# Weight pieces widened on ScalarE and scaled in place, and the last five quantisation steps beside the matrix stage

## The chip, the cores and the metric

The kernel runs on the eight cores of one Trainium2 chip. Every core executes the same program on two of the sixteen sequences; no core waits for another. The metric is the device time in microseconds of the slowest core.

## The reference

A sequence becomes 128 hidden columns of a state-space kernel plus one class token, so a core has T = 257 columns of width 1024. Four residual layers follow:

```python
h = h + attention(layernorm(h))       # 32 heads, causal, 1024 x 1024 weights wq wk wv wo
h = h + lowrank_ffn(layernorm(h))     # u1 1024->256, v1 256->2x2752, silu(g)*u, u2 ->256, v2 ->1024
h = h + layernorm(h) @ weight.T + bias                        # "wl"
h = h + mx_linear(silu(g) * u, w_down)    # g, u = mx_linear(layernorm(h), w_gate / w_up)
def mx_linear(x, w): return einsum('bsh,oh->bso', mx_qdq(x), mx_qdq(w))
```

`mx_qdq` works on groups of 32 neighbours: a power-of-two scale from the group's largest magnitude, division by it, rounding to an 8-bit float (3 mantissa bits, limited to +-240), and multiplication by the scale again. It is applied to the three large weights w_gate, w_up, w_down (8.5 million values in all) and to the activations.

## The kernel before

Everything stays in the core's memory; the weights stream in. The order on each engine is written out by hand. The stages, by the lines of their loops: the state-space part; `v` (8 blocks, value projection); `att` (16 groups g, where query and key units, scores, softmax and values of different groups overlap); `tail`; `wo` (8 blocks); `u1` (2); `ffn` (22 blocks); `v2` (8); `wl` (8); `end` (activations quantised); the matrix stage (22 blocks of gate and up, `mgate` and `mup`, then 8 of `down`).

**Quantised weights.** The three large weights are cut into 67 pieces of 128 rows by 1024 columns (every third of the last 24 has 704). A piece is loaded by SP into one of four slots (`xs`, `piece(p)` at L570). Its work is a software pipeline of *steps*, and a table, `piece_points`, says how many steps each block of each stage does: 11 in `v`, 16 in `att`, 2 in `tail`, 8 in `wo`, 2 in `u1`, 21 in `ffn`, 9 in `wl`. Step p does, on VectorE (L764 to L800): the group maxima of piece p (L285), the 8-bit limiting of piece p-2 (L281), a drain, the exponents of p (L267), a drain, the multiplication of piece p-2 by its scales (L786 or L793, from 8-bit float to bf16, one scale read for 32 values out of PSUM), and the scales of p into PSUM (L272). On POOL (`scale`, L674): scale, inverse, and the division of piece p (L687, a long product over the slot). SP loads piece p+2 when L281 has freed its slot.

**Turns.** A finished piece must be turned over: 16 pieces beside attention by DMA, from two buffers `dq`; the other 51 by eight transposes on TensorE (`turn`, L1460) into a PSUM bank that ScalarE copies out (`keep`, L1205). The plan gives `v` 7 turns, `wo` 8, `u1` 2, `ffn` 22, `v2` 2 and `end` 10.

**The order around it.** In a block of `ffn`, ScalarE does the silu of f (L1396) and `keep`; VectorE the product `act` (L1104) and a step; TensorE gate, up, a turn, and the `u2` product of f-2 (L1709). In a block of `wo` and `wl`, VectorE does a step and the residual (L1033), ScalarE a square (L1311), POOL adds two running sums for the layer norm (L702, L707) and then its part of the step. In `att`, VectorE does the head output (L1063 to L1073; L1064 reads two operands of SBUF), the maximum (L1052), and a step; TensorE's value product (L1634) waits for L1068. Gate, up and residual outputs use four PSUM banks in turn, so TensorE can be two blocks ahead. In the matrix stage VectorE multiplies `silu(gate)` with `up` (L1167) and, from block 4 on, quantises the results of earlier blocks (`act_quant`).

Of the kernel before, what the change touches and what calls it, by code (L numbers as in the profile page):

```python
# [20 lines left out]
P = 128  # L21
# [4 lines left out]
D = 1024  # L26
# [22 lines left out]
XS = 4  # L49
GU = 2 * NF - 1  # L50
# [60 lines left out]

def piece_points():
# [9 lines left out]
    for m in range(KD):  # L122
        put(("v", m), 1 + m % 2 if m < KD - 1 else 1)
# [18 lines left out]
ROUND_LAG = 2  # L142

PVB, QB = 6, 7
# [24 lines left out]
def turn_plan():  # L169

    plan, waiting, lately = {}, [], []
    for point in POINTS:
        count = PIECES if point == ("end",) else min(turns_most(point), len(waiting))
        if point == ("end",):
            waiting += lately + [p for p in range(PIECES) if not by_dma(p) and p + ROUND_LAG >= POINTS[point][0]]
# [15 lines left out]
def turn_bank(p):  # L191

    return QB if p in TURNS["end",] and pe_turns_before(p) % 2 else PVB
# [100 lines left out]
def tower(nc, io, out_d, mem):  # L294
# [66 lines left out]

    sq = sg
# [50 lines left out]
    size_p = ps[:, QB, 0:3 * (D // MG)].rearrange("p (n g) -> p n g", n=3)  # L413
# [32 lines left out]
    def squares_done(n, m):  # L446
# [9 lines left out]
             "z_copied", "q_max", "q_scales", "q_scaled", "q_limited", "q_done", "q_turned", "q_copied", "v_ones",  # L456
             "y_turned", "y_quant", "yq_turned", "yq_copied", "m_cls", "c_turned", "c_read", "c_quant", "c_back",
# [4 lines left out]
    dma_turned = [mem.sem(f"dma_turned{n}") for n in range(2)]  # L462
# [50 lines left out]
    def turned(p):  # L513

        if not by_dma(p):
            order = [q for point in POINTS for q in TURNS[point]]
            return sem["q_turned"], order.index(p) + 1
        return dma_turned[p % 2], 16 * sum(1 for q in range(p % 2, p + 1, 2) if by_dma(q))

    def place(p):  # L520
# [6 lines left out]
        return parts + [wd[:, f + whole:f + whole + 1, P * m:P * m + more]] if more else parts  # L527

# [31 lines left out]
    def _(sp):  # L560
# [15 lines left out]
        def turn(p):  # L576
# [4 lines left out]
            sp.dma_start_transpose(wgu[:, m], dq[:, p % 2]).then_inc(dma_turned[p % 2], 16)  # L581
# [6 lines left out]
        for i, point in enumerate(POINTS):  # L588
            for p in steps_at(*point):
                if p >= ROUND_LAG:  # L590
                    if p - ROUND_LAG + XS < PIECES:
                        piece(p - ROUND_LAG + XS)
# [13 lines left out]
    def _(pool):  # L606
# [67 lines left out]
        def scale(p):  # L674
# [4 lines left out]
            if p >= 3:  # L679

                pool.wait_ge(sem["q_done"], p - 2)
# [57 lines left out]
        for f in range(NF):  # L739
            steps("ffn", f)  # L740
        for m in range(KD):
            add_block(2, m)
# [5 lines left out]
        steps("end")  # L748

        for f in range(NF):  # L750
            n = block_rows(f)
            pool.wait_ge(*emptied(U["mup", f]))
            pool.tensor_copy(acls[0:n, f:f + 1], a_blk[0:n, f % 8, CLS:CLS + 1]).then_inc(sem["m_cls"], 1)  # L753


    @block.vector
    def _(v):
# [6 lines left out]
        def steps(*point):  # L764


            for p in steps_at(*point):
                old = p - ROUND_LAG
# [5 lines left out]
                if old >= 0:  # L774
                    n = piece_of(old)[0]
                    v.wait_ge(sem["q_scaled"], old + 1)
                    limited(v, q8[:, old % 2, 0:n], xs[:, old % XS, 0:n]).then_inc(sem["q_limited"], 1)
                v.drain()  # L778
                if p < PIECES:
                    exponent_of(v, amax).then_inc(sem["q_max"], 1)  # L780
                    v.drain()
                if old >= 0 and by_dma(old):
                    if by_dma(old - 2):

                        v.wait_ge(*turned(old - 2))
                    v.tensor_tensor(by_group(dq[:, old % 2, 0:n]), by_group(q8[:, old % 2, 0:n]),  # L786
                                    per_group(size_p[:, old % 3, 0:n // MG]), ALU.mult).then_inc(sem["q_done"], 1)
                elif old >= 0:
                    at = 0
                    for out in place(old):  # L790
                        k, width = out.shape[1:]
                        x, g = q8[:, old % 2, at:at + k * width], size_p[:, old % 3, at // MG:(at + k * width) // MG]
# [1127 lines left out]
```

## Time and profile before

| | us |
|---|---|
| median of three runs (574.55 to 577.08) | 574.82 |
| the profiled execution, slowest core | 573.51 |
| span of that core's instructions (core 2) | 572.0 |
| VectorE busy, TensorE busy, POOL busy, ScalarE busy (core 2) | 450.1, 453.6, 266.7, 183.0 |

The profile is that of one execution, on core 2. A row of the timeline gives start and length in us, engine, line, operation, output and input with their shapes, and in brackets how long the engine had been idle before it and who released it. Rows of one engine can overlap by up to a tenth, as an instruction starts while the one before drains. "PEclk" is TensorE's granted clock as a share of full speed (2.4 GHz; half of it is 1.2 GHz).

### The profile page before, as it was taken

The numbers are of one execution on the slowest core, as the hardware profiler recorded it, in microseconds if no ns is written. First come the engines' busy times: TensorE is split into PE (matmuls) and PEld (weight loads), VectorE is DVE, ScalarE is ACT, GpSimd is POOL, SyncE is SP. The second block draws the span as 40 slices with busy tenths as digits, with TensorE's granted clock in tenths as the row PEclk, the third lists the DMA queues.
The fourth block names the chain that finished last, engine by engine and source line by source line (L and its number), as shares of the span: only waits on it lengthen the run. The fifth ranks groups of instructions, "written<-read, shape, count | busy, mean of one in ns | idle before, by whom it ended". The sixth has DMA issues, their size and how long they took to land.

```text
span 572.0 us, 10393 instructions; the slowest of 8 cores (563.9 to 572.0 us)
## 1 busy us (share of the span) xinstructions
PE 453.6 (79%) x3054; PEld 374.8 (66%) x3054; DVE 450.1 (79%) x840; ACT 183.0 (32%) x396; POOL 266.7 (47%) x344
## 2 busy tenths in 40 slices
PE   0158769988999998876977999896798257989877
PEld 0146658877888887765855777684686235878745
DVE  4988769997588889998989699899389877377741
ACT  3745321443333333331321444342210107122210
POOL 3759913664544444543984465556635820000000
PEclk9977777888888889988998899998899875899989
DMA  6500001668566776753861467875626000000001
GB/s 160 193 0 2 3 1 37 204 238 269 156 184 186 183 185 185 183 134 112 286 226 41 143 211 247 237 237 189 221 68 203 2 1 1 2 2 1 2 19 56
DMA packets 37685, 71.62 MB, mean 125 GB/s; under 512 B 19968, under 2 KB 21248, under 8 KB 37632
## 3 DMA queue, kind: packets, MB, share of 16 engines
q1 hardware_dynamic: 37632, 70.98, 40.9%
q8 instruction: 26, 0.43, 0.3%
q14 instruction: 27, 0.22, 0.1%
HBM read 65.72 MB, written 1.05 MB: 117 GB/s over the span
## 4 chain that ended last, share of the span: by engine, by line
PE 37%; DVE 22%; DVEq 16%; issue 10%; DMA 6%; ACT 5%; POOL 3%; SPq 0%; ACTq 0%; POOLq 0%
PE ps L1493 20%; DVEq L778 7%; DMA quant<-wd 5%; PE ps L1812 4%; DVE quant L281 4%; DVE quant L285 4%; PE ps L1610 2%; DVEq L1066 2%; PE ps L1473 2%; PE ps L1634 2%; DVE quant L267 1%; DVEq L1062 1%; PE ps L1558 1%; POOL mx_weights L549 1%; DVE hT_t L1033 1%
## 5 line engine op out<-in xcount | busy, mean ns | idle before, releaser
L687 POOL TENSOR_TENSOR quant<-quant 128x1024 f32<-128x1024 f32 (+1 forms) x67 | 123.8, 1847 | 10.2 <-POOL quant L276 0.4
L1493 PE MATMUL ps<-yT_t,ring 128*128 128x257 f32 x416 | 105.8, 414 | 2.4 <-DVE hT_t L1033 2.4
L1493 PEld LDWEIGHTS ps<-yT_t,ring 128*128 128x128 f32 x416 | 85.3, 210 | 17.1 <-issue 3.8
L272 POOL TENSOR_SCALAR quant<-quant 128x32 int32<-128x32 int32 (+1 forms) x67 | 21.8, 326 | 125.0 <-DVE quant L267 123.9
L285 DVE TENSOR_REDUCE quant<-quant 128x32 f32<-128x1024 f32 (+1 forms) x67 | 78.6, 1173 | 1.9 <-DMA quant<-wd 1.0
L793 DVE TENSOR_TENSOR mx_weights<-quant,ps 128x1024 bf16<-128x1024 fp8e4 (+2 forms) x59 | 60.1, 1030 | 4.7
L1493 PE MATMUL ps<-pz,ring 128*128 128x257 f32 (+1 forms) x208 | 55.0, 406 | 10.4 <-DVE pz L1097 4.6
L281 DVE TENSOR_SCALAR quant<-quant 128x1024 fp8e4<-128x1024 f32 (+3 forms) x81 | 61.0, 754 | 2.6 <-POOL quant L687 1.3
L1493 PE MATMUL ps<-mx_weights,ring 128*128 128x257 f32 x224 | 59.8, 427 | 1.3 <-DVE mx_weights L996 1.3
L1493 PEld LDWEIGHTS ps<-pz,ring 128*128 128x128 f32 (+1 forms) x208 | 40.4, 201 | 22.0 <-issue 15.9
L1493 PEld LDWEIGHTS ps<-mx_weights,ring 128*128 128x128 f32 x224 | 47.0, 215 | 9.3 <-issue 1.7
L1493 PE MATMUL ps<-pz,mx_weights 128*128 128x257 bf16 (+1 forms) x352 | 43.2, 280 | 4.8 <-DVE yT_t L1167 3.4
L1473 PE MATMUL ps<-identb_t,mx_weights 128*128 128x128 bf16 (+1 forms) x392 | 36.1, 242 | 10.0 <-ACT mx_weights L1211 7.3
L1473 PEld LDWEIGHTS ps<-identb_t,mx_weights 128*128 128x128 bf16 (+1 forms) x392 | 29.2, 108 | 19.6 <-issue 14.8
L1493 PEld LDWEIGHTS ps<-pz,mx_weights 128*128 128x128 bf16 (+1 forms) x352 | 34.7, 100 | 11.1 <-issue 5.9
L1519 PE MATMUL ps<-ident_t,mx_weights 128*128 128x128 f32 x48 | 11.5, 425 | 35.2 <-DVE mx_weights L874 27.0
L753 POOL COPY acls_t<-yT_t 128x1 f32<-128x1 f32 (+1 forms) x22 | 4.0, 183 | 71.9 <-DVE yT_t L1167 71.3
L1211 ACT ACTIVATE mx_weights<-ps 128x1024 bf16<-128x1024 bf16 x27 | 27.5, 1019 | 18.6 <-PE ps L1473 18.6
L1519 PEld LDWEIGHTS ps<-ident_t,mx_weights 128*128 128x128 f32 x48 | 9.3, 222 | 36.8 <-issue 36.8
L1311 ACT ACTIVATE work<-hT_t 128x257 f32<-128x257 f32 x24 | 10.0, 418 | 72.1 <-DVE hT_t L1033 68.7
L549 POOL TENSOR_TENSOR mx_weights<-mx_weights 128x2048 f32<-128x2048 f32 x8 | 30.8, 3879 | 0.0
L1214 ACT ACTIVATE mx_weights<-ps 128x1024 bf16<-128x1024 bf16 (+1 forms) x24 | 21.7, 916 | 27.1 <-PE ps L1473 26.9
(254 smaller groups left out, 844.9 us busy)
## 6 DMA issues: line engine op xcount, KB each, us to landing
quant<-wgu SPq DMA_DIRECT2D x43, 512.0 KB, 3.8
quant<-wd SPq DMA_DIRECT2D x16, 512.0 KB, 4.6
ring<-v SPq DMA_DIRECT2D x12, 512.0 KB, 5.6
ring<-wv SPq DMA_DIRECT2D x8, 512.0 KB, 12.6
ring<-wq SPq DMA_DIRECT2D x8, 512.0 KB, 4.4
ring<-wk SPq DMA_DIRECT2D x8, 512.0 KB, 4.5
ring<-wo SPq DMA_DIRECT2D x8, 512.0 KB, 4.1
ring<-wl SPq DMA_DIRECT2D x8, 512.0 KB, 5.2
```

Of the source, the lines that this page charges most:

```text
L272: return v.tensor_scalar(scale.bitcast(I32), amax.bitcast(I32), float(EXP_TINY), float(-(7 << 23)), ALU.max, ALU.add)
L281: return v.tensor_scalar(q8, x, 240.0, -240.0, ALU.min, ALU.max, saturate=False)
L285: return v.tensor_reduce(amax, x, AX.X, ALU.max, apply_absolute_value=True)
L549: return engine.tensor_tensor(slots_[c % len(slots_)].rearrange("p h (k m) -> p h k m", k=8), p1[:, :, :, None].to_broadcast((P, HC, 8, 16 ...
L687: pool.tensor_tensor(x, x, per_group(inverse), ALU.mult).then_inc(sem["q_scaled"], 1)
L778: v.drain()
L793: last = v.tensor_tensor(out.rearrange("p k (g e) -> p k g e", e=MG), x.rearrange("p (k g e) -> p k g e", k=k, e=MG), g.rearrange("p (k g) ...
L1211: last = a.activation(wgu[:, m], bank, ACT.Copy)
L1214: last = a.activation(wd[:, f:f + whole, P * m:P * m + P], bank[:, 0:whole], ACT.Copy)
L1473: last = pe.transpose(bank[0:n, k], source, identb[:])
L1493: last = pe.matmul(unit_bank(kind, m)[0:rows_, 0:T], lhs(k), rhs(k), start=k == ks[0], stop=k == ks[-1])
L1812: last = pe.matmul(unit_bank("down", m)[:, 0:T], wd[0:n, f, P * m:P * m + P], aqT[0:n, f, 0:T], start=f == 0, stop=f == NF - 1)
```

## The change

A step becomes three deep. VectorE still limits piece p-2 (now "mid") and, in the place of the old scale computation, writes each scale as a *pair* of bf16 values into one 32-bit word of PSUM (the power-of-two scale's bits times 1 + 2^-16). ScalarE (new function `widen`) copies the 8-bit values of p-2 to bf16, straight to where they belong (the weight itself, or one of now three `dq` buffers). VectorE multiplies piece p-3 there, in place, both operands bf16, two values by one pair. The second drain of a step is gone; so is a wait of POOL for `q_done`.

The plan of steps moves: `v` does 9, `att` 16, `tail` 2, `wo` 8, `u1` 2, `ffn` 21, `v2` 1, `wl` 6 (none in its last two blocks), `end` 0, and the first five blocks of the matrix stage one each, after L1167 on VectorE. The last two pieces, 65 and 66, are loaded when the activations have been quantised. Turns: `v` 4, `wo` 8, `u1` 2, `ffn` 22, `v2` 2, `end` 8 (with bank 5 beside bank 6), and one each in blocks 2 to 6 of the matrix stage. In `end` only the second activation transpose now waits for the copies of the turns.

```diff
-ROUND_LAG = 2
+CLIP_LAG, ROUND_LAG = 2, 3
+PAIRED = 1.0 + 2.0**-16
+DQ = 3;  LATE_STEPS = 5;  LATE = (PIECES - 2, PIECES - 1)
...
-        put(("v", m), 1 + m % 2 if m < KD - 1 else 1)
+        put(("v", m), 2 if m == 3 else 1)
...
-    put(("v2",), 0)
+    put(("v2",), 1)
     for m in range(KD):
-        put(("wl", m), 1 if m else 2)
-    put(("end",), PIECES + ROUND_LAG)
+        put(("wl", m), 1 if m < 6 else 0)
+    put(("end",), 0)
+    for f in range(7):
+        put(("mx", f), 1 if f < LATE_STEPS else 0)
...
     # SP
+            if point == ("mx", 0):
+                sp.wait_ge(sem["y_quant"], NB)
+                for p in LATE:
+                    piece(p)
             for p in steps_at(*point):
+                if 0 <= p - CLIP_LAG:
+                    if p - CLIP_LAG + XS < LATE[0]:
+                        piece(p - CLIP_LAG + XS)
...
     # VectorE, steps()
-                if old >= 0:
-                    n = piece_of(old)[0]
-                    v.wait_ge(sem["q_scaled"], old + 1)
-                    limited(v, q8[:, old % 2, 0:n], xs[:, old % XS, 0:n]).then_inc(sem["q_limited"], 1)
+                if 0 <= mid < PIECES:
+                    n = piece_of(mid)[0]
+                    v.wait_ge(sem["q_scaled"], mid + 1)
+                    if mid >= 2:
+                        v.wait_ge(sem["q_wide"], mid - 1)
+                    limited(v, q8[:, mid % 2, 0:n], xs[:, mid % XS, 0:n]).then_inc(sem["q_limited"], 1)
+                    v.tensor_scalar(size_p[:, mid % 3, 0:n // MG], qsc[:, mid % 3, 1, 0:n // MG].bitcast(I32), PAIRED, None,
+                                    ALU.mult)
                 v.drain()
                 if p < PIECES:
                     exponent_of(v, amax).then_inc(sem["q_max"], 1)
-                    v.drain()
-                if old >= 0 and by_dma(old):
...
-                    v.tensor_tensor(by_group(dq[:, old % 2, 0:n]), by_group(q8[:, old % 2, 0:n]),
-                                    per_group(size_p[:, old % 3, 0:n // MG]), ALU.mult).then_inc(sem["q_done"], 1)
...
+                if old >= 0:
+                    v.wait_ge(sem["q_wide"], old + 1)
+                    for out, at, k, width in parts_of(old):
+                        out = out.rearrange("p k (g e two) -> p k g e two", e=MG // 2, two=2)
+                        g = size_p[:, old % 3, at // MG:(at + k * width) // MG].bitcast(BF16)
+                        g = g.rearrange("p (k g two) -> p k g two", k=k, two=2)
+                        last = v.tensor_tensor(out, out, g[:, :, :, None, :].to_broadcast((P, k, width // MG, MG // 2, 2)),
+                                               ALU.mult)
                     last.then_inc(sem["q_done"], 1)
-                if p < PIECES:
-                    scale_of(v, amax, size_p[:, p % 3, 0:w // MG])
...
     # ScalarE: called after heads_T in att, before square in wo and wl, after turns in v, u1, ffn, v2, mx
+        def widen(*point):
+            for p in steps_at(*point):
+                mid = p - CLIP_LAG
+                if not 0 <= mid < PIECES:
+                    continue
+                a.wait_ge(sem["q_limited"], mid + 1)
+                if by_dma(mid) and by_dma(mid - DQ):
+                    a.wait_ge(*turned(mid - DQ))
+                for out, at, k, width in parts_of(mid):
+                    last = a.activation(out, q8[:, mid % 2, at:at + k * width].rearrange("p (k m) -> p k m", k=k), ACT.Copy)
+                last.then_inc(sem["q_wide"], 1)
...
     # matrix stage: VectorE after act_block(f), POOL after its copy, ScalarE after silu(f), TensorE after gate and up of f
+            if f < LATE_STEPS:
+                steps("mx", f)
...
+            if ("mx", f) in POINTS:
+                turns("mx", f)
+                widen("mx", f)
...
     # TensorE, end
-        pe.wait_ge(sem["q_copied"], pe_turns_before(PIECES))
...
             pe.wait_ge(sem["y_quant"], b + 1)
+            if b:
+                pe.wait_ge(sem["q_copied"], turns_until(("end",)))
```

## Rows read from the trace of the kernel before

**Rows 1.** Cores: span and mean granted TensorE clock.
```profile
core 0: 569.2 us, clock 0.913
...
core 2: 572.0 us, clock 0.879
```

**Rows 2.** Stretches of core 2: length, busy per engine, PEclk, DMA share, GB/s.
```profile
137.80:211.40 73.60, 73.60 (x386) 65.25 (x386) 57.58 (x109) 25.50 (x69) 36.58 (x42) 0.81 0.71 184
211.40:260.00 48.60, 38.70 (x234) 33.65 (x233) 44.04 (x83) 15.96 (x46) 22.40 (x26) 0.95 0.63 168
...
421.00:470.80 49.80, 30.60 (x136) 23.99 (x135) 42.42 (x73) 3.35 (x8) 27.65 (x34) 0.88 0.25 78
```

**Rows 3.** Groups by shape, whole span: busy us, mean ns | idle before.
```profile
L793 DVE TENSOR_TENSOR mx_weights<-quant,ps 128x1024 bf16<-128x1024 fp8e4 x43 | 52.5, 1221 | 4.0
...
L1214 ACT ACTIVATE mx_weights<-ps 128x1024 bf16<-128x1024 bf16 x16 | 16.3, 1023 | 12.8 <-PE ps L1473 12.6
```

**Rows 4.** Timeline, TensorE in v, three blocks.
```profile
105.56 0.70 PE L1473 MATMUL ps<-identb_t,mx_weights 128*128 128x128 bf16 x8
106.09 4.46 PE L1493 MATMUL ps<-mx_weights,ring 128*128 128x257 f32 x16
...
111.43 4.46 PE L1493 MATMUL ps<-mx_weights,ring 128*128 128x257 f32 x16
...
119.44 4.46 PE L1493 MATMUL ps<-mx_weights,ring 128*128 128x257 f32 x16
```

**Rows 5.** Timeline, attention: VectorE, POOL, TensorE of one group; L1064 of the last.
```profile
235.83 1.22 DVE L786 TENSOR_TENSOR quant<-quant,ps 128x1024 bf16<-128x1024 fp8e4 x1 [0.16 <-issue]
...
237.31 1.48 DVE L1064 TENSOR_TENSOR mx_weights<-mx_weights 128x128 f32<-128x128 f32 x1
...
236.73 1.91 POOL L687 TENSOR_TENSOR quant<-quant 128x1024 f32<-128x1024 f32 x1
...
239.38 1.05 PE L1634 MATMUL ps<-mx_weights 128*128 128x33 f32 x8 [0.67 <-DVE mx_weights L1068]
...
261.52 0.28 DVE L1064 TENSOR_TENSOR mx_weights<-mx_weights 128x128 f32<-128x128 f32 x1
```

**Rows 6.** Timeline, ffn: VectorE, POOL and ScalarE around two steps.
```profile
378.48 1.28 DVE L281 TENSOR_SCALAR quant<-quant 128x1024 fp8e4<-128x1024 f32 x1
...
381.35 0.47 DVE L1104 SCALAR_TENSOR_TENSOR work<-ps,b_t,work 128x257 f32<-128x257 f32 x1
...
382.87 0.69 DVE L281 TENSOR_SCALAR quant<-quant 128x1024 fp8e4<-128x1024 f32 x1
...
377.30 1.91 POOL L687 TENSOR_TENSOR quant<-quant 128x1024 f32<-128x1024 f32 x1
...
380.16 0.48 ACT L1396 ACTIVATE work<-ps,b_t 128x257 f32<-128x257 f32 x1 [0.82 <-PE ps L1493]
```

**Rows 7.** Timeline, wl: VectorE's first step and one residual, POOL.
```profile
421.10 0.89 DVE L285 TENSOR_REDUCE quant<-quant 128x22 f32<-128x704 f32 x1 [0.16 <-issue]
...
447.14 1.53 DVE L1033 SCALAR_TENSOR_TENSOR hT_t<-work,bias_t,hT_t 128x257 f32<-128x257 f32 x1
...
446.47 1.91 POOL L687 TENSOR_TENSOR quant<-quant 128x1024 f32<-128x1024 f32 x1
...
458.45 0.92 POOL L707 TENSOR_TENSOR ln_t<-ln_t,work 128x257 f32<-128x257 f32 x1
```

**Rows 8.** Timeline, end: VectorE's last product, TensorE's first activation transpose.
```profile
479.91 2.36 DVE L1142 TENSOR_TENSOR quant<-quant 128x1024 bf16<-128x1024 fp8e4 x2
...
483.04 1.86 PE L1755 MATMUL ps<-identb_t,quant 128*128 128x128 bf16 x16 [1.42 <-ACT mx_weights L1216]
```

**Rows 9.** Timeline, matrix stage: TensorE's blocks 0 to 4, block 8, first act_quant.
```profile
486.43 10.57 PE L1493 MATMUL ps<-pz,mx_weights 128*128 128x257 bf16 x80 [1.42 <-ACT pz L1419]
...
503.10 0.39 PE L1787 MATMUL ps<-identb_t,quant 128*128 128x128 bf16 x4
...
497.54 0.69 DVE L285 TENSOR_REDUCE quant<-ps 128x16 f32<-128x512 f32 x1
```

More of the change, by code:

```diff
@@ L49 @@
 XS = 4
+DQ = 3
 GU = 2 * NF - 1
@@ L174, in turn_plan @@
         if point == ("end",):
-            waiting += lately + [p for p in range(PIECES) if not by_dma(p) and p + ROUND_LAG >= POINTS[point][0]]
+            waiting, lately = waiting + lately, []
         plan[point] = waiting[:count]
@@ L191, in turn_bank, with turns_until @@
 def turn_bank(p):
-    return QB if p in TURNS["end",] and pe_turns_before(p) % 2 else PVB
+    return SQS_BANK if p in TURNS["end",] and pe_turns_before(p) % 2 else PVB
+def turns_until(point):
+    order = list(POINTS)
+    return sum(len(TURNS[q]) for q in order[:order.index(point) + 1])
 def turn_bank_free(p):
@@ L360, in tower @@
     sg, at = view(work, 0, [2, T])
+    dq_third, _ = view(work, at, [D], BF16)
+    y_scales, _ = view(work, 0, [NB, 3, D // MG])
+    DQS = (dq[:, 0], dq[:, 1], dq_third)
     sq = sg
@@ L461, in tower @@
     x_in = [mem.sem(f"x_in{n}") for n in range(XS)]
-    dma_turned = [mem.sem(f"dma_turned{n}") for n in range(2)]
+    dma_turned = [mem.sem(f"dma_turned{n}") for n in range(DQ)]
     out_sem = [mem.sem(f"out{n}") for n in range(4)]
@@ L517, in turned @@
             return sem["q_turned"], order.index(p) + 1
-        return dma_turned[p % 2], 16 * sum(1 for q in range(p % 2, p + 1, 2) if by_dma(q))
+        return dma_turned[p % DQ], 16 * sum(1 for q in range(p % DQ, p + 1, DQ) if by_dma(q))
     def place(p):
@@ L527, in place, with parts_of @@
         return parts + [wd[:, f + whole:f + whole + 1, P * m:P * m + more]] if more else parts
+    def parts_of(p):
+        at = 0
+        for out in ([DQS[p % DQ].rearrange("p (k m) -> p k m", k=KD)] if by_dma(p) else place(p)):
+            k, width = out.shape[1:]
+            yield out, at, k, width
+            at += k * width
     def load_chunk(queue, n):
@@ L740, in _ @@
             steps("ffn", f)
+        steps("v2")
         for m in range(KD):
@@ L747, in _ @@
         centre(3)
-        steps("end")
         for f in range(NF):
@@ L767, in steps @@
             for p in steps_at(*point):
-                old = p - ROUND_LAG
+                mid, old = p - CLIP_LAG, p - ROUND_LAG
                 if p < PIECES:
@@ L1097, in _ @@
             v.tensor_tensor(pT[:, m], unit_bank("u1", m)[:, 0:T], r, ALU.mult).then_inc(sem["unit_dve"], 1)
+        v.wait_ge(*turned(max(q for q in range(2, PIECES, DQ) if by_dma(q))))
         for f in range(NF):
@@ L1106, in _ @@
             steps("ffn", f)
+        steps("v2")
         with_norm("v2", B2, 2)
         with_norm("wl", BL, 3)
-        steps("end")
         def mx_quant(*jobs, rstd=None):
@@ L1190, in _ @@
             act_block(f)
+            if f < LATE_STEPS:
+                steps("mx", f)
             if f >= 4 and f % 4 < 2:
@@ L1342, in _ @@
             turns("v", m)
+            widen("v", m)
         value_rows(KD - 1)
@@ L1385, in _ @@
                 heads_T(g - 4)
+            if g < GROUPS:
+                widen("att", g)
+            elif g < GROUPS + 2:
+                widen("tail", g - GROUPS)
         for m in range(KD):
+            widen("wo", m)
             square(1, m)
@@ L1390, in _ @@
             turns("u1", m)
+            widen("u1", m)
         for f in range(NF):
@@ L1398, in _ @@
             turns("ffn", f)
+            widen("ffn", f)
         a.wait_ge(sem["act_used"], NF)
@@ L1404, in _ @@
         turns("v2")
+        widen("v2")
         for m in range(KD):
+            widen("wl", m)
             square(3, m)
             turns("wl", m)
+        widen("end")
         turns("end")
@@ L1822, in _ @@
                 product(kind, f, n, lambda k: wgu[:, blk, k, first:first + n], lambda k: yqT[:, k], range(KD))
+            if ("mx", f) in POINTS:
+                turns("mx", f)
             if f >= 4 and f % 4 == 0:
```

55 lines of the change are left out of this document (24 added, 31 removed).

## The prediction

> **What bounds it now.** I read the cores first [rows 1]: core 2 is the slowest, and two kinds of core differ in clock. The table of stretches says when [rows 2]: from 137.8 to 211.4 us core 2 has TensorE busy all the time at a granted 0.81, a mixture of its two levels; from 211.4 on the clock is 0.95 and TensorE has idle time. So in `v` and early `att` TensorE sets the pace on this core, later VectorE does, and in `wl` VectorE by far (TensorE 30.6 us busy of 49.8). Then I read the chain of waits for the places, and the timelines of those places engine by engine. The reader should see that VectorE is rarely alone: where its instruction reads long operands of SBUF it stands until POOL's L687 is through. L281 took 1.28 us when L687 ran from 377.30 to 379.21, and 0.69 otherwise [rows 6]; L1064 took 1.48 against 0.28 [rows 5]; L1033 took 1.53 and ended 0.29 after L687 [rows 7]. A VectorE instruction made shorter just ahead of such a stand gains nothing.
>
> **What one step costs.** The multiplication takes 1.22 us for 1024 values [rows 3]. No row has two 16-bit operands. Bounds: 1.22 (no gain), and 0.69, the time of L281 for 1024 values when it stands for nobody [rows 6]. I take 0.69, since both operands are dense pairs, and keep both. The removed drain gives 0.17 (L786 starts that much after its predecessor's end). The pair instruction stands for the old scale instruction one for one, but between L281 and the exponents, so it adds 0.10 to any loop that goes L281, exponents, POOL, L281. Widening: the nearest row is ScalarE's 1.02 for 1024 bf16 values [rows 3].
>
> A page speaks against the 0.69: the Trainium skill, "VectorE: DVE Perf Modes", section on the perf-mode tier table, lists `tensor_tensor` with any PSUM operand at one value per cycle; the scale pair lies in PSUM. By it the multiplication stays at 1.22, and the sum would be that of rival 2.
>
> **v: -3.7.** TensorE-bound on core 2. A lone turn adds 0.53 between two units (105.56 to 106.09 us) [rows 4]; a block with two turns lasts 8.01 (111.43 to 119.44) against 5.34 with one, since the second waits for ScalarE's copy: 3.2 extra. Now three single and two double, then two single and one double: 0.53 + 3.2 = 3.7. ScalarE's new copy fits: a block gives it about 3.9 us of work in 4.8.
>
> **att: -3.9.** While the clock is 0.81, nothing: TensorE is the bound. In the later groups (seven until 258, of which I count six, as the stage begins 3.7 earlier) TensorE waits 0.67 per group for L1068 [rows 5]. L1068 is late as L1064 stands until L687 ends. With 0.53 and 0.17 off, L1064 would start at about 236.6, just ahead of L687 at 236.73, and take 0.28. Then TensorE sets the pace: 6 x 0.67 = 4.0, less a little: -3.9. If it comes behind L687, 0. The widening stands after the exponentials and ends some 0.6 us before ScalarE's next unit copy is due; without that cover it would delay the unit by what is lacking.
>
> **wo: -1.0.** POOL works without a gap here, 4.57 per block over its last five, of which up to 0.45 is standing for VectorE. Bounds -2.3 and 0. **u1 and v2: +0.2.** Two steps less 0.2 each on the way to `pT`; in `v2` the one step is hidden on VectorE by its 2.2 us of idle time before the first residual, but POOL's part (2.75) delays its running sums by 0.6.
>
> **ffn: +1.6.** Here a new wait comes. ScalarE now does silu(f), keep(f), widen(f), and widen waits for L281 of step f, which follows L1104 of f. So silu(f+1) comes after it. The loop is L1104 to maxima 0.39, maxima to L281 1.13 (from 381.35 to 382.87 in all) [rows 6], L281 0.69, hand-over 0.10, widen and silu 1.40 (1.02 + 0.48, overlapped by 0.1), hand-over 0.11: 3.82. POOL's loop is about as long: L281's end, pair and exponents 0.19, POOL's end 3.15 later, and 0.55 of L281: 3.89; before, 3.79. With the 704 pieces three steps take 11.44 against 11.22. Six steps on full pieces by 0.09 and five cycles by 0.22: +1.6. The gain of 0.7 per step on VectorE is thus lost to these two loops; TensorE, 3.1 to 3.25 per block, is not the bound. The DMAs are as many as before and each has two steps' time as before. Bounds: -2 (neither loop quite closes) and +5.
>
> **wl: -8.7.** Nine steps become six. I follow POOL: it adds two sums after residual m (1.35), then does 2.75 of scaling, and L1033 of m+1 stands until L687 ends, so a block lasts 4.4, or 3.9 with a short piece, whatever the multiplication costs. From 421.1 [rows 7]: residuals at 426.2, 429.5, 433.4, 437.7, 442.0, 446.0, then 447 and 448 with no step. POOL's last sum ends at 451.5 instead of 459.4, and the layer norm needs another 0.8 less, as the residual of block 7 is then long done: -8.7. Bounds -11 (VectorE's own 3.9 per block) and -5.
>
> **end: -1.7.** VectorE's 11.5 us of quantising stay the bound. But the first activation transpose need not wait for the copies of ten turns: its data is there at 481.1, the second's at 482.3, and it started at 483.04 [rows 8]. With the order of copies kept, the first matrix product comes at 484.7 instead of 486.43 [rows 9].
>
> **Matrix stage: +7.0.** The five steps hang on each other through three engines. L1167(f) 0.42, maxima 1.13, L281 0.69 (standing for L687 in two steps), widen 1.0, silu(f+1) 0.45, hand-overs 0.4: up to 4 us per block in f = 0, 1, less later, where TensorE alone needs 2.1 (10.57 for five) [rows 9]. TensorE can go two blocks ahead, no further, and its five turns (0.9 each) use one bank, so each waits for ScalarE's copy of the one before. Followed through, block 7 ends 24 us after the stage's start instead of 16.7 (486.43 to 503.10) [rows 9], and act_quant(0), 11.1 us after it now (497.54), starts at 17.8. TensorE and VectorE are balanced from there to block 21 (waits of about 1 us in four blocks), so the shift stays. Bounds +4 (TensorE's turns alone, 4.5) and +12. Loads of 65 and 66 have 8 us from the end of the quantising; behind them on SP are the output stores, 50 us away, and behind POOL's two scalings its one-column copies, needed at block 8.
>
> **The sum.** -3.7 - 3.9 - 1.0 + 0.2 + 1.6 - 8.7 - 1.7 + 7.0 = -10.2. The profiled execution took 573.5 (span 572.0), 1.3 below the median of the runs; 573.5 - 10.2 = 563.3, and the median 564.5.
>
> **Rivals.**
> 1. *ScalarE's order binds harder in ffn* (slower). If TensorE's turn of f is so late that keep(f) runs after L281 rather than before it, it enters the loop: 3.82 + 0.92 = 4.74 per block against 3.66 on average now, 21 x 1.1 = 23 us, less the 1.6 counted: 586. For it: ScalarE loses its lead of a block over VectorE. Against: keep ended 0.4 to 0.6 before L281's end in the blocks of the timeline. It decides from 0.57 per block on (all other terms give 12). Full or in part, 0.12.
> 2. *The multiplication stays at 1.22, or L1064 still comes behind L687.* Attention gains nothing; `wl` and `ffn` hardly care. 564.5 + 4 = 568.5. For it: the margin is about 0.1 us, and no row shows the rate. 0.30.
> 3. *The late steps cost twice.* If ScalarE's and POOL's waits in the matrix stage add up instead of overlapping, or a denser TensorE is granted less clock, so that the stage costs 12 and attention gives nothing: 573.5, no change. 0.15.
> 4. *The clock is kinder.* Core 0, at full clock in attention [rows 1], gains 0.67 in 16 groups, not six; if the slow cores were granted as much: 564.5 - 7 = 557. For it nothing but core 0. 0.08.
>
> **Numbers.** The forecast has 0.35, its own range 560 to 567. The range of 555 to 575 takes in rivals 2 and 4, and most of 3. Half a per cent, 2.9 us, is about what a measurement of this kernel can tell from no change. Faster: forecast, rivals 2 and 4, and a little of 3: 0.75. Same: most of 3 and some of 1: 0.14. Slower: 0.11.
>
> **What would show it.** A multiplication row near 0.69 us, or 1.22. L1064 at 0.28 in attention. Silu in ffn released by L281 through the copy, and blocks near 3.8. In `wl`, L1033 still ending with L687, and POOL's last sum about 8 us sooner after the stage's start. Block 7 of the matrix stage about 24 us after its start. Wrong if ScalarE's queue holds TensorE in attention, which I have put at nothing, or if the 0.81 stretch on cores 2 to 5 moves.

## The result, and the profile after

The changed kernel took 561.76 us (median of four executions, 555.13 to 568.28) beside 575.95 for the kernel before; the ratio is 0.9653, 95% interval 0.9595 to 0.9712. A second set gave 0.9664 (0.9606 to 0.9722). The median lies between two kinds of execution: two of the four had all cores above a mean clock of 0.91 (555.13 and 556.61), two had a pair of cores at 0.84 to 0.88 (566.92 and 568.28), and the ratio is of the first kind.

The profiled execution took 555.13. By cores, as in [rows 1]:

```profile
core 2: 547.7 us, clock 0.924
...
core 6: 553.4 us, clock 0.926
```

Core 2, which was the slowest before at a clock of 0.879, is 24.3 us shorter and no longer the slowest. No core has the granted 0.81 in attention that core 2 had in [rows 2]. So a stage is compared twice below: on core 2, which lost that clock, and on full-clock cores (before: the median of cores 0, 1, 6 and 7; after: of all eight). The stages are cut at the first product of `v`, the first and the last value product of attention, the last residual of `wo`, the last product of `u1` (`pT`, L1097), the last `act` of ffn, the last residual of `v2`, the first matrix product, and the product `silu(gate)` times `up` of block 21 ("act block 21").

| stage, us | forecast | core 2 | full clock, before -> after |
|---|---|---|---|
| `v` to the first value product | -3.7 | -7.7 | 62.6 -> 61.3: -1.3 |
| attention | -3.9 | -18.2 | 104.5 -> 88.4: -16.1 |
| tail and `wo` | -1.0 | -2.4 | 36.6 -> 34.9: -1.7 |
| `u1` and `v2` | +0.2 | +0.4 | 31.8 -> 32.0: +0.2 |
| ffn | +1.6 | +1.3 | 81.2 -> 82.6: +1.4 |
| `wl`, its layer norm, `end` | -10.4 | -5.8 | 77.2 -> 70.8: -6.4 |
| matrix stage to block 21 | +7.0 | +7.0 | 53.7 -> 60.7: +7.0 |
| down product to the end | 0 | +2.0 | 32.3 -> 33.7: +1.4 |

The new multiplication, by the groups of core 2 (after the bar: busy us, mean ns, idle before), stands against 1221 ns in [rows 3]:

```profile
L1261 ACT ACTIVATE mx_weights<-quant 128x1024 bf16<-128x1024 fp8e4 x43 | 45.4, 1056 | 59.1 <-DVE quant L297 59.0
...
L823 DVE TENSOR_TENSOR mx_weights<-mx_weights,ps 128x1024 bf16<-128x1024 bf16 x43 | 29.5, 686 | 2.8 <-ACT mx_weights L1261 2.5
```

One group of attention after, core 2 (the lines of before are in [rows 5]: the product L1064 is now L1089, POOL's division L687 is L717, the value product L1634 is L1693):

```profile
215.27 0.69 DVE L823 TENSOR_TENSOR work<-work,ps 128x1024 bf16<-128x1024 bf16 x1
...
216.13 0.28 DVE L1089 TENSOR_TENSOR mx_weights<-mx_weights 128x128 f32<-128x128 f32 x1
216.34 1.91 POOL L717 TENSOR_TENSOR quant<-quant 128x1024 f32<-128x1024 f32 x1
...
218.18 1.05 PE L1693 MATMUL ps<-mx_weights 128*128 128x33 f32 x8
```

The product starts 0.21 us ahead of the division and takes 0.28; TensorE's wait of 0.67 is gone. The last three groups have no query or key unit. Before, VectorE sets them, 6.89 us each (the value products of the last two, core 0):

```profile
245.43 1.05 PE L1634 MATMUL ps<-mx_weights 128*128 128x33 f32 x8 [1.92 <-DVE mx_weights L1068]
...
252.33 1.05 PE L1634 MATMUL ps<-mx_weights 128*128 128x33 f32 x8 [2.66 <-DVE mx_weights L1068]
```

After, on core 2, they follow the one at 218.18 by 4.93, 5.57 and 4.69 us:

```profile
223.11 1.05 PE L1693 MATMUL ps<-mx_weights 128*128 128x33 f32 x8 [0.49 <-DVE mx_weights L1093]
...
228.68 1.05 PE L1693 MATMUL ps<-mx_weights 128*128 128x33 f32 x8 [0.60 <-ACT mx_weights L1405]
...
233.37 1.05 PE L1693 MATMUL ps<-mx_weights 128*128 128x33 f32 x8 [0.84 <-ACT mx_weights L1405]
```

Two windows, core 0 of before over its attention and core 2 of after over its own (length, busy per engine, PEclk, DMA share, GB/s), show who sets the pace: TensorE is busy 84% of the first and 96% of the second.

```profile
147.81:252.33 104.52, 87.98 (x548) 77.86 (x547) 94.62 (x179) 35.21 (x101) 52.11 (x60) 0.98 0.71 185
```

```profile
144.94:233.37 88.43, 84.99 (x547) 76.68 (x547) 68.69 (x180) 50.46 (x116) 50.14 (x60) 1.00 0.81 214
```

In `v`, where I expected 3.7, TensorE now waits for ScalarE, and ScalarE for VectorE:

```profile
107.71 1.06 ACT L1261 ACTIVATE mx_weights<-quant 128x1024 bf16<-128x1024 fp8e4 x1 [2.76 <-DVE quant L297]
...
110.69 0.41 PE L1639 MATMUL ps<-ident_t,mx_weights 128*128 128x128 f32 x2 [1.00 <-ACT mx_weights L1380]
...
111.53 1.06 ACT L1261 ACTIVATE mx_weights<-quant 128x1024 bf16<-128x1024 fp8e4 x1 [0.99 <-DVE quant L297]
...
115.42 1.01 PE L1532 MATMUL ps<-identb_t,mx_weights 128*128 128x128 bf16 x8 [3.65 <-ACT mx_weights L1242]
116.22 5.62 PE L1552 MATMUL ps<-mx_weights,ring 128*128 128x257 f32 x16
```

The widening stands 2.76 us for the limiting (L297) with ScalarE's value copies behind it. The second wait shown is for ScalarE's copy of the turn before (L1242). Behind it the granted clock is 0.50 up to about 120.1 us, so TensorE's next 16 products take 5.62 us instead of the 3.65 that 16 such products took at 106.04.

At the end of `wl` the residuals are done early and POOL is not:

```profile
423.07 0.49 DVE L1058 SCALAR_TENSOR_TENSOR hT_t<-work,bias_t,hT_t 128x257 f32<-128x257 f32 x1
...
424.25 1.91 POOL L717 TENSOR_TENSOR quant<-quant 128x1024 f32<-128x1024 f32 x1
426.12 0.72 POOL L732 TENSOR_TENSOR ln_t<-ln_t,hT_t 128x257 f32<-128x257 f32 x1
426.80 0.64 POOL L737 TENSOR_TENSOR ln_t<-ln_t,work 128x257 f32<-128x257 f32 x1
...
426.99 1.20 PE L1563 MATMUL ps<-ln_t,ones_t 128*128 128x257 f32 x2 [7.22 <-POOL ln_t L732]
```

And in ffn and in the matrix stage the silu (L1448, L1502) waits in ScalarE's queue behind the widening of the block before, which waits for L297; VectorE's product (L1130, L1196) follows:

```profile
339.94 0.68 DVE L297 TENSOR_SCALAR quant<-quant 128x1024 fp8e4<-128x1024 f32 x1
...
340.72 1.06 ACT L1261 ACTIVATE mx_weights<-quant 128x1024 bf16<-128x1024 fp8e4 x1 [1.43 <-DVE quant L297]
...
341.68 0.46 ACT L1448 ACTIVATE work<-ps,b_t 128x257 f32<-128x257 f32 x1
...
342.31 0.49 DVE L1130 SCALAR_TENSOR_TENSOR work<-ps,b_t,work 128x257 f32<-128x257 f32 x1 [0.72 <-PE ps L1768]
...
459.13 0.88 ACT L1261 ACTIVATE mx_weights<-quant 128x640 bf16<-128x640 fp8e4 x2 [3.56 <-DVE quant L297]
...
459.92 0.37 ACT L1502 ACTIVATE work<-ps 128x257 f32<-128x257 f32 x1
...
460.39 0.43 DVE L1196 TENSOR_TENSOR yT_t<-ps,work 128x257 f32<-128x257 f32 x1 [0.39 <-ACT work L1502]
...
476.18 0.39 PE L1849 MATMUL ps<-identb_t,quant 128*128 128x128 bf16 x4
```

The last row is the transpose of the first quantised block, 22.97 us after the first matrix product (453.21); before it was 16.67 [rows 9].

### The profile page after: what moved, and what is told of

It is laid out like the page before. It is cut to its first block, busy times and chain, and to the rows that moved or that the text cites. A ratio compares the mean times of both kernels' runs of the same rounds, so it can differ in the third digit from the quotient of the medians.

```text
span 553.4 us, 10542 instructions; the slowest of 8 cores (546.8 to 553.4 us)
## 1 busy us (share of the span) xinstructions
PE 429.0 (78%) x3054; PEld 356.0 (64%) x3054; DVE 402.0 (73%) x840; ACT 244.9 (44%) x471; POOL 266.7 (48%) x344
## 4 chain that ended last, share of the span: by engine, by line
PE 35%; DVE 22%; DVEq 14%; issue 14%; ACT 7%; DMA 4%; POOL 4%; SPq 0%; ACTq 0%; POOLq 0%
PE ps L1552 16%; DVEq L814 8%; PE ps L1874 4%; DVE quant L297 4%; DMA quant<-wgu 3%; PE ps L1693 3%; PE ps L1669 2%; DVE quant L301 2%; POOL quant L717 1%; ACT work L1448 1%; PE ps L1617 1%; POOL ln_t L737 1%; PE ps L1680 1%; PE ps L1618 1%; PE ps L1532 1%
## 5 line engine op out<-in xcount | busy, mean ns | idle before, releaser
L717 POOL TENSOR_TENSOR quant<-quant 128x1024 f32<-128x1024 f32 (+1 forms) x67 | 123.9, 1849 | 10.0 <-POOL quant L292 0.2
L1552 PE MATMUL ps<-yT_t,ring 128*128 128x257 f32 x416 | 94.0, 381 | 1.5 <-POOL yT_t L743 1.5
L1261 ACT ACTIVATE mx_weights<-quant 128x1024 bf16<-128x1024 fp8e4 (+2 forms) x59 | 52.5, 902 | 76.7 <-DVE quant L297 76.7
L1552 PEld LDWEIGHTS ps<-yT_t,ring 128*128 128x128 f32 x416 | 77.8, 191 | 12.4 <-issue 1.9
L297 DVE TENSOR_SCALAR quant<-quant 128x1024 fp8e4<-128x1024 f32 (+3 forms) x81 | 64.9, 802 | 4.2 <-POOL quant L717 2.6
L1552 PE MATMUL ps<-pz,ring 128*128 128x257 f32 (+1 forms) x208 | 52.7, 401 | 8.3 <-DVE pz L1122 5.6
L1552 PE MATMUL ps<-mx_weights,ring 128*128 128x257 f32 x224 | 56.5, 409 | 1.0 <-DVE mx_weights L1021 1.0
L1552 PEld LDWEIGHTS ps<-pz,ring 128*128 128x128 f32 (+1 forms) x208 | 40.9, 199 | 16.0 <-issue 9.3
L1552 PEld LDWEIGHTS ps<-mx_weights,ring 128*128 128x128 f32 x224 | 45.0, 206 | 8.5 <-issue 1.6
L1532 PE MATMUL ps<-identb_t,mx_weights 128*128 128x128 bf16 (+1 forms) x392 | 32.7, 226 | 23.0 <-ACT mx_weights L1242 14.6
L1532 PEld LDWEIGHTS ps<-identb_t,mx_weights 128*128 128x128 bf16 (+1 forms) x392 | 25.9, 101 | 35.3 <-issue 32.5
L1552 PEld LDWEIGHTS ps<-pz,mx_weights 128*128 128x128 bf16 (+1 forms) x352 | 34.9, 102 | 12.0 <-issue 6.2
L1578 PE MATMUL ps<-ident_t,mx_weights 128*128 128x128 f32 x48 | 10.0, 379 | 36.9 <-DVE mx_weights L899 26.8
L823 DVE TENSOR_TENSOR mx_weights<-mx_weights,ps 128x1024 bf16<-128x1024 bf16 (+2 forms) x59 | 34.2, 590 | 2.5 <-ACT mx_weights L1261 2.1
L1242 ACT ACTIVATE mx_weights<-ps 128x1024 bf16<-128x1024 bf16 x27 | 27.4, 1015 | 4.6 <-PE ps L1532 4.6
```

The lines of the kernel that those rows point to most:

```text
L297: return v.tensor_scalar(q8, x, 240.0, -240.0, ALU.min, ALU.max, saturate=False)
L717: pool.tensor_tensor(x, x, per_group(inverse), ALU.mult).then_inc(sem["q_scaled"], 1)
L823: last = v.tensor_tensor(out, out, g[:, :, :, None, :].to_broadcast((P, k, width // MG, MG // 2, 2)), ALU.mult)
L1242: last = a.activation(wgu[:, m], bank, ACT.Copy)
L1261: last = a.activation(out, q8[:, mid % 2, at:at + k * width].rearrange("p (k m) -> p k m", k=k), ACT.Copy)
L1532: last = pe.transpose(bank[0:n, k], source, identb[:])
```

## The experiments

Stage times are those of full-clock cores unless said otherwise. The first run shows that a ratio is good to about 1%; that is too coarse to tell most of the single edits below from the changed kernel (0.9653), so each is judged by the stage that it was aimed at. The diffs are shortened.

**The kernel before, once more** (no edit).

> The kernel before, once more, to see which of its times are its own. Theory A (the clock level of 0.81 on cores 2 to 5 between 90 and 214 us belonged to that one execution): no core shows it again, an attention group takes 6.89 us on every core, as on core 0, and the slowest core's span is 564 to 569 us. Theory B (the kernel earns that level): cores 2 to 5, or others, show it again in the same stretch with groups of 7.2 us, and the span is near 572 us. Either way the ratio to the kernel before is 1.00.

Against itself: 578.85 us, ratio 1.0107 (1.0053 to 1.0161). Its cores:

```profile
core 0: 577.8 us, clock 0.858
...
core 3: 563.1 us, clock 0.920
```

Now cores 0, 1, 6 and 7 took 57.6 us for the first eight groups, 7.2 each, and cores 2 to 5 took 55.1 to 55.6: the pattern of the first execution turned round. Theory A falls. Of theory B the sign came, on other cores and with a longest span of 578.2 us instead of 572. Which cores are lowered belongs to the execution; that this kernel earns the level is not shown, since the changed kernel is met by it as well (below).

**The changed kernel, once more** (no edit).

> The changed kernel once more, beside the others, to see which of its times are its own. Theory A (the clock of 0.81 comes to any kernel and takes attention back to TensorE's pace): cores at full clock end at 544 to 554 us, cores with the lower clock at 560 to 566, where an attention group takes 7.2 us as in the kernel before. Rival (the change itself has freed the clock): no core shows it.

557.39 us (554.59 to 569.23), ratio 0.9664. In the profiled execution no core was lowered, all stages repeat within 0.3 us of the first set's medians, and the spans are 545.9 to 554.0; in two of the six executions a pair of cores ended at 562.3 to 567.5. That the change frees the clock is not so: kernels with all of its widening had the lowered pairs, as the plan without late steps below, and as the run with POOL's last scaling moved, where cores 2, 3, 6 and 7 took 57.64 us for eight groups, 7.21 each.

**The multiplication at the old rate.** ScalarE still widens, and the multiplication reads the 8-bit values (piece 62 apart); what is computed stays the same. The added wait is VectorE's for its own multiplication of the step before, which still reads the buffer.

```diff
+                    if mid >= 2:
+                        v.wait_ge(sem["q_done"], mid - 1)
...
-                        last = v.tensor_tensor(out, out, g[:, :, :, None, :].to_broadcast((P, k, width // MG, MG // 2, 2)),
+                        x = q8[:, old % 2, at:at + k * width].rearrange("p (k g e two) -> p k g e two", k=k, e=MG // 2, two=2)
+                        x = out if old == LATE[0] - ROUND_LAG else x
+                        last = v.tensor_tensor(out, x, g[:, :, :, None, :].to_broadcast((P, k, width // MG, MG // 2, 2)),
```

> The changed kernel, but the multiplication reads the 8-bit values instead of the widened ones; ScalarE still widens, and its result is overwritten. Theory A (the 16-bit rate is worth far more than its own 0.53 us, as it brings the heads' product of two SBUF operands in front of POOL's division): the multiplication takes 1.22 us, that product stands until the division ends (1.4 us instead of 0.28), a group of attention takes 6.9 to 7.0 us instead of 6.11, its last three 6.9 instead of 5.1, attention is 14 to 17 us longer, and the whole 16 to 22 us: back at the kernel before or above it. Rival (the gain of attention comes from the removed drain or from the clock; VectorE has slack): 0.53 us per step hidden, the whole 0 to 6 us longer than the changed kernel, ratio to before 0.965 to 0.975.

578.15 us, ratio 1.0035 (0.9986 to 1.0083); the profiled execution 570.24, 15.1 above the changed kernel's. Attention 104.1 us (+15.7), `wo` +1.75, `v2` +1.25, the down product -1.65, every other stage of the table within 0.4. One group:

```profile
206.32 1.22 DVE L827 TENSOR_TENSOR work<-quant,ps 128x1024 bf16<-128x1024 fp8e4 x1
...
207.39 1.91 POOL L717 TENSOR_TENSOR quant<-quant 128x1024 f32<-128x1024 f32 x1
...
207.71 1.74 DVE L1093 TENSOR_TENSOR mx_weights<-mx_weights 128x128 f32<-128x128 f32 x1
...
210.04 1.05 PE L1697 MATMUL ps<-mx_weights 128*128 128x33 f32 x8 [0.69 <-DVE mx_weights L1097]
```

The product falls 0.32 us behind the division and stands to its end; the wait of TensorE is back: theory A holds. With the slow rate the whole change is worth nothing that can be measured.

**Three drains, then eight, ahead of the heads' product.**

```diff
                 steps("att", g)
+                for _ in range(3):
+                    v.drain()
```

> The changed kernel with three drains on VectorE behind each step of attention, 0.3 to 0.5 us of nothing just ahead of the heads' product. Theory A (the product with two SBUF operands must start before POOL's division, which it now does by 0.2 us): it falls behind the division and stands, 1.4 to 1.9 us instead of 0.28; the value product of TensorE comes 0.7 to 0.9 us later; a group takes 6.8 to 7.0 us instead of 6.11 and one of the last three 6.8 instead of 5.06: attention 13 to 16 us longer for less than 8 us of drains. Rival (VectorE has about 1.1 us of slack in a group, so that 0.5 us is hidden): the first twelve groups stay at 6.11, the last three take 0.5 more each: 1 to 2 us.

Ratio 0.9711 (0.9631 to 0.979); attention 90.9 us, +2.5. Eleven of the first twelve groups take what they took before (6.11), as the rival has it, and the last three take 1.1 more together. In the remaining one the product fell 0.47 us behind the division and took 1.59, and the group took 7.47: theory A, once. That makes the 2.5. Timeline of one of the eleven groups, and below it the same with eight drains:

```profile
201.23 0.28 DVE L1089 TENSOR_TENSOR mx_weights<-mx_weights 128x128 f32<-128x128 f32 x1
201.25 2.04 POOL L717 TENSOR_TENSOR quant<-quant 128x1024 f32<-128x1024 f32 x1
```

```profile
200.91 1.91 POOL L717 TENSOR_TENSOR quant<-quant 128x1024 f32<-128x1024 f32 x1
...
201.09 1.88 DVE L1089 TENSOR_TENSOR mx_weights<-mx_weights 128x128 f32<-128x128 f32 x1
...
203.56 1.05 PE L1695 MATMUL ps<-mx_weights 128*128 128x33 f32 x8 [0.69 <-DVE mx_weights L1093]
```

Three drains left the product 0.02 us in front, and this time POOL stood a little (2.04 instead of 1.91). So I took eight.

> As with three drains, which moved the heads' product by 0.20 us only and left it 0.02 us in front of POOL's division, but eight drains (some 0.8 us by the 0.1 us each that the three took). Theory A (a threshold: once behind the division the product stands to its end): 1.5 to 1.9 us instead of 0.28 in every group, the first twelve groups 6.8 to 7.1 us instead of 6.15 with three drains, attention 12 to 17 us longer than the changed kernel. Rival (a smooth cost): five drains more than three cost as much again as the three did, attention 4 to 5 us longer than the changed kernel.

Ratio 0.9932 (0.9891 to 0.9974); attention 102.7 us, +14.3 against +2.5 with three. It is a threshold: started 0.02 us ahead the product takes 0.28, started 0.18 behind it takes 1.6 us more, in thirteen groups. A group of the first twelve then takes 7.0 us on average instead of 6.1.

**The late steps back before the matrix stage.**

```diff
-LATE_STEPS = 5
+LATE_STEPS = 0
...
-        put(("v", m), 2 if m == 3 else 1)
+        put(("v", m), 1 + m % 2 if m < KD - 1 else 1)
...
-        put(("wl", m), 1 if m < 6 else 0)
+        put(("wl", m), 1 if m else 2)
```

> The changed kernel with its last five steps back before the matrix stage: the plan of the kernel before (11 steps in the value projection, 9 in wl), and one in the stage behind the low-rank network. Theory A (from the traces of both: the late steps save 4.6 us per step in wl and cost 7.0 in the matrix stage, some 4 at the layer norm behind wl and 1.5 in the down product): wl +11.5, value projection +3, matrix stage -7, layer norm to first product -4 to -5.5, down -1.5: the whole within 3 us of the changed kernel, ratio to before 0.962 to 0.973. Rival (the late steps carry the gain, as by the terms on record: -8.7 and -3.7 against +7.0): 5 to 8 us longer than the changed kernel, ratio 0.974 to 0.98.

574.79 us (574.44 to 575.18; every execution has two or more cores at 570 us or above). The cores at full clock in attention (2 to 7) end at 552.2 to 556.2, some 5 us behind the changed kernel: `v` +8.2, attention +1.2, ffn +0.5, `wl` +5.5, last residual to first product -3.5, matrix stage -6.5, down -1.0. The size is at the lower end of the rival's and the place is in neither: the move of the late steps pays in `v`, where on core 3 TensorE waits 1.55 and 2.93 us for ScalarE's value copies and 2.80 and 2.15 for the copy that a second turn needs. Outside `v` this plan is 2.9 us shorter, so there the move loses. This execution also has both clocks; the first eight groups of cores 0 and 3, one window each:

```profile
155.30:212.90 57.60, 57.60 (x313) 51.47 (x312) 36.25 (x96) 28.07 (x63) 28.80 (x34) 0.81 0.69 187
```

```profile
155.30:204.10 48.80, 48.80 (x312) 44.27 (x312) 36.92 (x96) 27.70 (x63) 27.91 (x34) 1.00 0.85 218
```

At 0.81 a group takes 7.21 us, exactly as on core 2 of the kernel before: there the change gives nothing. At 1.00 it takes 6.11.

**POOL's last scaling behind the running sums.**

```diff
             add_block(3, m)
-            steps("wl", m)
+            if m != 5:
+                steps("wl", m)
+        steps("wl", 5)
```

> The changed kernel with one edit in POOL's order: the scaling of the last step in wl (2.75 us) stands behind the last running sums instead of in front of them. Theory A (that scaling alone keeps TensorE's column means waiting: residual 7 is done at 423.6 us, the sums end at 427.4): the means start 2.5 to 2.9 us sooner and everything behind them, ratio to before 0.960. Rival (the scaling now collides with VectorE's statistics, or the means wait for another): 0 to 1 us gained, or a loss of up to 1.5.

Ratio 0.9624 (0.955 to 0.9698). From the last residual to the first matrix product 26.8 us instead of 29.5:

```profile
427.88 0.48 DVE L1060 SCALAR_TENSOR_TENSOR hT_t<-work,bias_t,hT_t 128x257 f32<-128x257 f32 x1
...
428.92 0.63 POOL L737 TENSOR_TENSOR ln_t<-ln_t,work 128x257 f32<-128x257 f32 x1
429.10 1.20 PE L1565 MATMUL ps<-ln_t,ones_t 128*128 128x257 f32 x2 [6.66 <-POOL ln_t L732]
...
430.48 1.91 POOL L717 TENSOR_TENSOR quant<-quant 128x1024 f32<-128x1024 f32 x1
```

Theory A holds: the scaling alone held the column means.

**The widening behind the next silu**, in ffn and (the same edit) in the matrix stage.

```diff
-            turns("ffn", f)
-            widen("ffn", f)
+            if f:
+                widen("ffn", f - 1)
+            turns("ffn", f)
+        widen("ffn", NF - 1)
```

> The changed kernel with ScalarE's widening of block f put behind the silu of block f+1, in the low-rank network and in the matrix stage. Theory A (in the matrix stage the widening holds back the next silu, as the trace shows: silu 1 starts when the widening of block 0 ends; in the low-rank network POOL's loop of 3.89 us is the longer one): matrix stage to block 7 23.5 instead of 25.6 us, low-rank network unchanged within 0.5 us. Rival (ScalarE's order sets the low-rank network too, as the term on record had it with 3.82 us): 1.5 us less there as well. Second rival (the matrix stage is held by the turns in one bank or by VectorE's own work): no change.

Ratio 0.9593 (0.9493 to 0.9693). Matrix stage to act block 7 23.5 us instead of 25.6, ffn 80.9 instead of 82.6. In the matrix stage silu 1 (L1504) now comes first and VectorE is not kept:

```profile
459.99 0.39 ACT L1504 ACTIVATE work<-ps 128x257 f32<-128x257 f32 x1 [3.05 <-PE ps L1555]
...
460.50 0.88 ACT L1261 ACTIVATE mx_weights<-quant 128x640 bf16<-128x640 fp8e4 x2
...
461.28 0.42 DVE L1196 TENSOR_TENSOR yT_t<-ps,work 128x257 f32<-128x257 f32 x1
```

Theory A holds for the matrix stage, its rival for ffn: there ScalarE's order sets the pace.

**The pair behind the exponents.**

```diff
-                    v.tensor_scalar(size_p[:, mid % 3, 0:n // MG], ..., PAIRED, None, ALU.mult)
                 v.drain()
                 if p < PIECES:
                     exponent_of(v, amax).then_inc(sem["q_max"], 1)
+                if 0 <= mid < PIECES:
+                    v.tensor_scalar(size_p[:, mid % 3, 0:n // MG], ..., PAIRED, None, ALU.mult)
```

> The changed kernel with the pair instruction (0.1 us) behind the exponents instead of in front of them, so that POOL gets the exponents sooner. Theory A (POOL's loop sets the low-rank network, and the pair lies in it): 0.10 us per step, 1.5 to 2 us less there, 0.3 to 0.6 in wl; attention unchanged, as TensorE sets it. Rival (ScalarE's order sets the network): 0 to 0.3 us.

Ratio 0.9639 (0.9574 to 0.9705); ffn 82.4 (-0.2), `wl` 40.9 (-0.4). Theory A falls for ffn. POOL's loop seems to lie just behind ScalarE's: in the combination below, which has both edits, ffn takes 79.2, 1.7 less than with the widening moved alone. The two edits without the others were not run.

**The widening of `v` one block later.**

```diff
             turns("v", m)
-            widen("v", m)
+            if m:
+                widen("v", m - 1)
         value_rows(KD - 1)
+        widen("v", KD - 1)
```

> The changed kernel with ScalarE's widening in the value projection put one block later (behind the turns of block m+1). Theory A (ScalarE's copy of the values waits in its queue behind a widening, which waits for VectorE's limiting; so TensorE stood 1.00 us for it at 110.7 and part of the 3.65 us at 115.4): the stretch from the first value product to the first output of attention is 2 to 4 us shorter than 61.3. Rival (the two turns in one block alone cost it, through the one bank): less than 0.5 us.

Ratio 0.96 (0.9517 to 0.9684). `v` to the first value product took 55.9 to 58.5 us instead of 61.3. So the widening's place in ScalarE's queue made the wait. Part was given back later: on five of the six full-clock cores the last seven groups took 42.3 us instead of 39.6. The window from 215 to 230 us of core 0, here and (second) in the changed kernel, shows a lower clock: here TensorE waited 1.52 us at 216.2 and was then granted 0.50 from about 218.5 to 225.4 us.

```profile
215.00:230.00 15.00, 12.79 (x69) 11.42 (x69) 11.35 (x28) 7.04 (x18) 6.98 (x9) 0.77 0.78 193
```

```profile
215.00:230.00 15.00, 12.41 (x88) 11.14 (x87) 12.55 (x34) 8.33 (x21) 9.04 (x10) 1.00 0.83 212
```

**The edits together**: POOL's order, both silu orders, the pair, and at most one turn in a block of `v`.

```diff
-    return PIECES if point == ("end",) else {"v": 2, "v2": 3}.get(point[0], 1)
+    return PIECES if point == ("end",) else {"v2": 3}.get(point[0], 1)
```

> Four edits of the changed kernel together: POOL's last scaling in wl behind the running sums, the widening behind the next silu, the pair behind the exponents, and at most one turn in a block of the value projection (the second turn of block 5 waited 3.65 us for ScalarE's copy of the first, at 111.8 us of the trace). Theory A (four separate stretches of the chain): -2.7 at the layer norm, -2 in the matrix stage, -2 in the low-rank network, -4 to -5 in the value projection, in all -10 to -12, the slowest core at full clock 541 to 543 us instead of 553, ratio to before 0.945. Rival (the turns pushed out of the value projection come back in wo and in front of the activation transposes, and the gains don't add): -5, ratio 0.955.

```profile
core 0: 538.5 us, clock 0.920
...
core 7: 533.0 us, clock 0.931
```

All eight cores are at full clock in this execution, 540.14 us, the shortest here. Against the changed kernel: `v` -5.7, ffn -3.4, last residual to first product -3.1, matrix stage -2.2. The gains add. In `v` one turn a block does as much as moving the widening: the wait needed both the widening ahead of a copy and a second turn behind that copy. But the median of its eight executions is 556.94 (540.14 to 558.94) beside 576.21 for the kernel before, and hardly below the 557.39 of the changed kernel's second set: in six of them two to four cores end at 553.3 to 557.3 us with a mean clock below 0.89. Lowered cores of the changed kernel end at 561.8 to 567.5, so they gain as well; but the changed kernel had such cores in two of four and two of six executions. Whether the edits bring the lower clock more often is open.

> The four edits together and the widening of the value projection one block later. With at most one turn a block, one wait is left there (1.19 us for ScalarE at 112.4 us of that trace). Theory A: 0.5 to 1.2 us less than with the four, the slowest core at full clock 533 to 538 us, ratio to before 0.94. Rival: no change against the four.

With the widening of `v` moved as well: 558.43 us median, 542.92 the shortest, `v` 55.2 us on full-clock cores, 0.4 less than with the four. That is nearer to the rival: with one turn a block little is left to gain there.

## Why the prediction was right or wrong

The direction and the range held (561.76 in 555 to 575), and the forecast of 564.5 was 2.7 off the median. The sum was not right for its terms: -10.2 was made of an attention gain far too small, and of gains in `v` and `wl` too large. That the median came so near is in part luck: the profiled executions differ by 18.4 us (573.51 to 555.13), and the median lies between two kinds of execution and is itself of neither. (The last step of the sum is 0.1 off too: 563.3 and 1.3 are 564.6.)

- **What one step costs.** Right: 686 ns, the lower bound I took. The rival that kept 1.22 is out, and with it what I drew from the Trainium skill, "VectorE: DVE Perf Modes", section on the perf-mode tier table: the scale pair lies in PSUM, and the multiplication still ran at 686 ns for 1024 values. The measurement decides.
- **att: -3.9.** The term that was mis-sized most. Its mechanism was right to 0.1 us: the product starts 0.21 us ahead of the division, takes 0.28, and TensorE's 0.67 is gone. Wrong was where I let it count. First, I took the 0.81 of core 2 up to 211 us for a property of the kernel; it was one of that execution (the prediction's own last sign of being wrong). Nor do the rows show the mixture of two levels that I read into it: core 2 has 0.81 in every window of 8 us from 152 to 208. That a lowered core gains nothing there was right, as the plan without late steps shows. At full clock all twelve groups with a query or key unit gain, from 7.0 on average to 6.1. Second, the last three groups have no unit, so that VectorE sets them before, and they gain 1.8 each on average: 6.89 to 4.93, 5.57 and 4.69, where I counted 0.67. The rival "the clock is kinder" (557, at 0.08) is what the profiled execution did, with a larger gain per group than the 0.67 that it took. The runs with the old rate and with eight drains give 15.7 and 14.3 of the 16.1 back. The Trainium skill, "SBUF — State Buffer", section "Who interferes with whom", says that a VectorE instruction with two SBUF inputs and a GpSimd instruction that reads SBUF exclude each other and that whichever issues first has the ports for its whole length; 0.28 us at 0.02 us ahead and 1.88 at 0.18 behind agree.
- **v: -3.7.** Wrong: -1.3 at full clock. The failed step is "ScalarE's new copy fits". I counted its work and not its waiting: in order, behind VectorE's limiting, it holds the value copies. Moving it one block gave 3 to 5, and one turn a block 5.7.
- **wo: -1.0** (measured -1.7 at full clock) lies within its bounds, and **u1 and v2: +0.2** came as forecast.
- **ffn: +1.6.** Right in size (+1.4), and in the loop that I named first: with the widening moved the 1.7 come back. Rival 1, that loop at full strength, did not happen.
- **wl: -8.7, end: -1.7.** Mis-sized: -5.8 on core 2 for -10.4. On core 2 the step in `v2` delays the first step by 0.9, and the last sum ends 32.8 us after it, 5.4 sooner instead of 7.9: two residuals stood 2.2 us, and POOL's last scaling stood in front of the last sums (2.7, by the run that moved it). The 0.8 at the layer norm did not come. `end` itself gave 1.3 of 1.7, from 15.25 to 13.98 us.
- **Matrix stage: +7.0.** Right to 0.1, and kept to block 21; the first quantising of results starts 17.75 us after the stage's start, for a forecast of 17.8. (The 16.7 that the prediction gives for the end of block 7 is the transpose of [rows 9], which came at 22.97 instead of 24.) ScalarE's order is 2.1 of it. The rest, VectorE's steps and the turns, was not taken apart.
- **Down: 0.** Missed by 1.4 to 2.0. On core 2 TensorE is granted 0.88 to 0.89 there against 0.95 and 0.93. From act block 21 to the first output sum (L1199, after the change L1230), and from that one to the last, the median core took 14.1 and 15.2 us before and 15.2 and 15.8 after; with the multiplication at the old rate the same late steps gave 14.3 and 15.2. What lowers the clock there is open.

## What to carry to other kernels

A profile of several cores should be read on two cores of different clock before a gain is counted on one of them, and a term for a bound engine needs its stage cut where the work changes, here where the units end. Where two engines exclude each other, look at who starts first: here 0.2 us of start made one instruction 1.6 us longer and a pass 0.9, and the 0.53 of the shortened instruction itself is the smaller part. An in-order engine that gets a new copy pays for what the copy waits for; put it behind the work that others need next.

## What the runs showed of the hardware

A granted clock of 0.81, between TensorE's two levels of 1.2 and 2.4 GHz, came to pairs of neighbouring cores, to different pairs in different executions, while the other cores ran the same groups at 1.00. It costs the kernel before 2 us in eight groups (57.64 for 55.6) and kernels with the change's widening 8.8 (57.64 for 48.8), as TensorE sets the pace there: the better the other engines are hidden, the more the clock of the slowest pair decides the time of the chip.
